# Fourth MoE layer of a fused MetaFormer: units in expert pairs, gelus of 1024 columns, outputs weighed and added per pair

## What was changed

Unit k is now, in each half of the layer (two chunks, 16 units), expert k % 16 // 2 on chunk 2 * (k // 16) + k % 2, so units 2p and 2p+1 share an expert and its bias. The eight PSUM banks become slices of one tensor. ScalarE waits for both units of a pair and applies each gelu to 1024 columns. The second product of a pair goes into the two halves of one output bank, with one bias matmul of 512 columns. VectorE multiplies that bank by the gates in place (512 columns) and adds it to the residual (512 columns); the last pair is added in two halves. Low halves stay one per unit. Chunks 0 and 1 are stored after 16 units, chunks 2 and 3 after the halves of the last pair.

```diff
+        psum = ctx.enter_context(nc.psum_tensor("psum", [P, 8 * 512], fp32))
+        bank = [psum[:, 512 * i:512 * i + 512] for i in range(8)]
...
+        def last_unit(k):
+            return k // 16, k % 16 // 2, 2 * (k // 16) + k % 2
...
-                sp.wait_ge(S["out_added"], added_before(3) + units[3] * (c + 1))
+                sp.wait_ge(S["out_added"], added_before(3) + (2 * units[3] if c < 2 else 4 * units[3] - 3 + c))
...
-                    for k in range(N):
+                    for k in range(0, N, 2):
                         n = first_unit[m] + k
-                        act.wait_ge(S["h_out"], n + 1)
+                        q, e, c = last_unit(k)
+                        act.wait_ge(S["h_out"], n + 2)
                         if n >= DEPTH:
-                            act.wait_ge(S["second_out"], n - DEPTH + 1)
+                            act.wait_ge(S["second_out"], n - DEPTH + 2)
                         for dst, done in ((g, "act_out"), (gh, "unit_high")):
-                            nc.scalar.activation(dst[:, n % DEPTH, :], bank[k % 4][:, :], ACT.Gelu,
-                                                 bias=K["b1_3"][:, k % units[m]:k % units[m] + 1],
-                                                 scale=1 / WSCALE).then_inc(S[done], 1)
+                            nc.scalar.activation(dst[:, n % DEPTH:n % DEPTH + 2, :].rearrange("p a c -> p (a c)"),
+                                                 psum[:, 512 * (k % 4):512 * (k % 4) + 1024], ACT.Gelu,
+                                                 bias=K["b1_3"][:, e:e + 1], scale=1 / WSCALE).then_inc(S[done], 2)
...
-                for t in range(4):
-                    x = 4 * c + t
-                    last = V.scalar_tensor_tensor(res[:, x, :], bank[4 + j % 4][:, 64 * t:64 * t + 64],
-                                                  rp[:, x, e:e + 1], res[:, x, :], ALU.mult, ALU.add)
-                last.then_inc(S["out_added"], 1)
...
+                def weigh(j):
+                    q, e, _ = last_unit(j)
+                    pair = bank[4 + j // 2 % 4].rearrange("p (t c) -> p t c", c=C)
+                    dve.wait_ge(S["second_out"], n0 + j + 2)
+                    V.tensor_tensor(pair, pair, bc(rp[:, 8 * q:8 * q + 8, e], C), ALU.mult).then_inc(S["last_weighed"], 1)
+
+                def add(j):
+                    q, e, _ = last_unit(j)
+                    pair = bank[4 + j // 2 % 4].rearrange("p (t c) -> p t c", c=C)
+                    dve.wait_ge(S["last_weighed"], j // 2 + 1)
+                    if j > 0:
+                        dve.wait_ge(S["out_added"], added_before(m) + j)
+                    parts = 2 if j == N - 2 else 1
+                    for part in range(parts):
+                        s = slice(8 // parts * part, 8 // parts * (part + 1))
+                        t = slice(8 * q + s.start, 8 * q + s.stop)
+                        V.tensor_tensor(res[:, t, :], pair[:, s, :], res[:, t, :], ALU.add)\
+                            .then_inc(S["out_added"], 2 // parts)
+
+                for k in range(0, N + 4, 2):
+                    if k >= 4:
+                        weigh(k - 4)
+                    if k < N:
+                        low_half(k)
+                    if k >= 4:
+                        add(k - 4)
...
-                    out_bank, at = (bank[4 + k // 2 % 4], 256 * (k % 2)) if m == 1 else (bank[4 + k % 4], 0)
-                    if m == 3 and k >= 4:
-                        pe.wait_ge(S["out_added"], added_before(m) + k - 3)
-                    if m == 1 and k >= 8 and k % 2 == 0:
+                    out_bank, at = bank[4 + k // 2 % 4], 256 * (k % 2)
+                    if k >= 8 and k % 2 == 0:
                         pe.wait_ge(S["out_added"], added_before(m) + k - 6)
-                    if m == 3:
-                        T.matmul(out_bank[:, 0:256], K["sel3_rows"][:, P * un:P * un + P],
-                                 b2both[:, :].unsqueeze(1).broadcast_to([P, 4, 64]),
+                    if m == 3 and k % 2 == 0:
+                        T.matmul(out_bank, K["sel3_rows"][:, P * un:P * un + P],
+                                 b2both[:, :].unsqueeze(1).broadcast_to([P, 8, 64]),
                                  start=True, stop=False, skip_group_check=True)
...
-                    for k in range(N + PLAIN_LAG - 1):
-                        if early_units <= k + ahead < N:
-                            first(k + ahead)
-                        if k >= PLAIN_LAG - 1:
-                            second(k - PLAIN_LAG + 1)
+                    for k in range(0, N + 2, 2):
+                        if k + 4 < N:
+                            first(k + 4)
+                            first(k + 5)
+                        if k >= 2:
+                            second(k - 2)
+                            second(k - 1)
```

More of the change, by code:

```diff
@@ L219, in metaformer @@
         DEPTH = 8
-        HIGH_LAG, LAG, PLAIN_LAG = 2, 5, 3
+        HIGH_LAG, LAG = 2, 5
         ring = DEPTH * 512
@@ L230, in metaformer @@
         b2both = sb("b2both", [P, 64], fp16)
-        bank = [ctx.enter_context(nc.psum_tensor(f"bank{i}", [P, 512], fp32)) for i in range(8)]
+        psum = ctx.enter_context(nc.psum_tensor("psum", [P, 8 * 512], fp32))
+        bank = [psum[:, 512 * i:512 * i + 512] for i in range(8)]
         loaded = {pk: sem("loaded_" + pk) for pk in packs}
@@ L240, in metaformer @@
             "logits_out sub_ready second_max tanh_ready exp_ready comb_ready comb_T comb_act comb_vec b2_ready "
-            "h_out act_out cb_out weighted out_added pair_weighed pair_folded routed b2_both acc_copied acc_T skip_added unit_high unit_low_vec unit_low_pool second_out acc_in "
+            "h_out act_out cb_out weighted out_added pair_weighed last_weighed pair_folded routed b2_both acc_copied acc_T skip_added unit_high unit_low_vec unit_low_pool second_out acc_in "
             "logit_product logit_summed value_product tap_row_summed kv1_out kv1_in shift_out shift_in att_sub att_exp mix_set mix_out pb_out pbias_in "
@@ L1100, in plain_units, with low_half @@
                 N, n0 = chunks * units[m], first_unit[m]
[L1101 to L1108, removed]
+                def low_half(k):
+                    n = n0 + k
+                    dve.wait_ge(S["unit_high"], added_before(m) + k + 1)
+                    V.tensor_tensor(gl[:, n % DEPTH, :], g[:, n % DEPTH, :], gh[:, n % DEPTH, :],
+                                    ALU.subtract).then_inc(S["unit_low_vec"], 1)
+                def weigh(j):
[22 more added lines that the diff above has]
+                        add(k - 4)
             def mix_weights():
@@ L1524, in first @@
                     n, c, un = n0 + k, k // U, k % U
+                    if m == 3:
+                        _, un, c = last_unit(k)
                     hb = 2 if cfg["swiglu"] else 4
```

## The computation

```python
def step(acc, params):
    w1, bb1, w2, bb2, we = params
    h = jax.nn.gelu(xf @ w1 + bb1, approximate=False)   # 64 -> 128
    y = h @ w2 + bb2                                    # 128 -> 64
    return (acc + we[:, None] * y, None)                # we: top-2 softmax weight, 0 elsewhere
out, _ = jax.lax.scan(step, jnp.zeros_like(xf), (W1, b1, W2, b2, cw.T))
```

## The kernel as it stood

| what | us |
|---|---|
| median time | 428.29 |
| the profiled execution's own time | 430.35 |
| its span in the profile | 428.5 |
| first gelu of the last MoE begins | 384.65 |
| last gelu of the last MoE ends | 421.68 |
| VectorE's last low half begins | 421.01 |
| VectorE's last 20 adds (L1020), from 421.61 to | 426.32 |
| TensorE, work of two units, from 396.45 to | 398.76 |
| of that, a pause for GpSimd's low half | 0.28 |
| last store, issue begins | 426.34 |

### Profiler output for the unedited kernel

How to read it: one execution, slowest core, us unless ns; L and a number is a source line. 1 busy time by engine, 2 the same in 40 slices (tenths; PEclk the granted TensorE clock), 3 DMA queues, 4 the chain that set the end, 5 groups by cost and what they waited for, 6 DMA issues and landing times. The chain is left out here.

```text
span 428.5 us, 8865 instructions
## 1 busy us (share of the span) xinstructions
PE 343.9 (80%) x3314; PEld 199.0 (46%) x3314; DVE 363.9 (85%) x1238; ACT 211.3 (49%) x396; POOL 118.8 (28%) x126
## 2 busy tenths in 40 slices
PE   6889869879887597999999888910889696199994
PEld 3356424436574342666666554700334231046663
DVE  4987887799997786899999997788867978778997
ACT  2683555232103234888887683500364353049993
POOL 4000020200000002888888680000000027404542
PEclk9998989999999688999999999965889985589998
DMA  8900000000000000000000000000000001000000
GB/s 327 409 23 2 2 2 0 2 1 0 2 0 2 1 2 0 2 3 3 2 2 2 2 4 2 0 1 0 2 1 2 0 8 26 17 2 2 14 15 26
DMA packets 3226, 9.73 MB, mean 23 GB/s; under 512 B 624, under 2 KB 1392, under 8 KB 3056
## 3 DMA queue, kind: packets, MB, share of 16 engines
q1 hardware_dynamic: 1520, 5.23, 3.1%
q10 hardware_dynamic: 1152, 3.42, 2.0%
q0 software_dynamic: 512, 0.53, 0.7%
HBM read 8.63 MB, written 0.52 MB: 21 GB/s over the span
## 5 line engine op out<-in xcount | busy, mean ns | idle before, releaser
L369 POOL TENSOR_TENSOR kvx_mem<-kvx_mem 128x512 f16<-128x512 f32 x64 | 74.4, 1164 | 98.8 <-ACT kvx_mem L515 98.8
L1472 PE MATMUL bank<-xs 128*128 128x512 f16 x149 | 42.4, 447 | 36.6 <-DVE bst L701 35.1
L1567 PE MATMUL bank<-w_high,kvx_mem 128*128 128x64 f16 x768 | 60.0, 193 | 3.9 <-POOL kvx_mem L369 1.6
L1567 PEld LDWEIGHTS bank<-w_high,kvx_mem 128*128 128x128 f16 x768 | 52.6, 98 | 15.8 <-POOL kvx_mem L379 2.7
L1567 PE MATMUL bank<-w_low,kvx_mem 128*128 128x64 f16 x768 | 59.9, 193 | 0.0
L1536 PE MATMUL bank<-xs,w_high 128*128 128x512 f16 x128 | 50.2, 392 | 8.0 <-DVE kvx_mem L1074 4.5
L1567 PEld LDWEIGHTS bank<-w_low,kvx_mem 128*128 128x128 f16 x768 | 49.3, 98 | 7.3
L1537 PE MATMUL bank<-xs,w_low 128*128 128x512 f16 x128 | 49.9, 390 | 0.0
L510 ACT ACTIVATE kvx_mem<-bank 128x512 f32<-128x512 f32 x64 | 38.1, 597 | 21.3 <-PE bank L1537 21.3
L1074 DVE SCALAR_TENSOR_TENSOR kvx_mem<-kvx_mem,bank 128x512 f32<-128x512 f32 x64 | 43.6, 683 | 5.8 <-ACT kvx_mem L510 4.7
L1472 PEld LDWEIGHTS bank<-xs 128*128 128x128 f16 x149 | 16.1, 112 | 60.6 <-DVE bst L701 36.8
(11 more groups left out here) (351 smaller groups left out, 741.3 us busy)
## 6 DMA issues: line engine op xcount, KB each, us to landing
kvx_mem<-in_m SPq DMA_DIRECT2D x1, 2560.0 KB, 13.1
pack_l<-in_l ACTq DMA_DIRECT2D x1, 898.5 KB, 18.4
kvx_mem<-in_m SPq DMA_DIRECT2D x1, 768.0 KB, 18.5
pack_l<-in_l SPq DMA_DIRECT2D x1, 586.5 KB, 14.8
pack_x<-in_x SPq DMA_DIRECT2D x2, 256.0 KB, 4.4
pack_half<-in_half ACTq DMA_DIRECT2D x1, 512.0 KB, 12.4
pack_c<-in_c ACTq DMA_DIRECT2D x1, 512.0 KB, 14.7
kvx_mem<-in_m ACTq DMA_DIRECT2D x2, 256.0 KB, 17.4
```

The lines of the kernel that those rows point to most:

```text
L369: nc.gpsimd.tensor_tensor(gl[:, n % DEPTH, :], gw[:, n % DEPTH, :], gh[:, n % DEPTH, :], ALU.subtract).then_inc(S["unit_low_pool"], 1)
L1472: T.matmul(bank[unused][:, :], xs[:, 0:P], xs[:, 0:512], start=True, stop=True)
L1567: mm = T.matmul(out_bank[:, at + 64 * t:at + 64 * t + 64], part[:, n % DEPTH, P * t:P * t + P], w[f"w2_{m}"][:, 64 * un:64 * un + 64], sta ...
```

## Measured

Faster: a run takes 0.93% less time than it did.

The changed kernel takes 424.95 us as the median of 13 runs (423.99 to 428.17). The kernel before took 430.19 us in the 13 runs made beside them (427.85 to 430.49). The ratio is 0.9907 (95% interval 0.9883 to 0.993): faster by 0.9%, about 4.0 us. The two medians lie 5.2 us apart, and more than the ratio says, because the runs of the kernel before fall into two groups (six from 427.85 to 429.06, seven from 430.19 to 430.49) and a median takes one of them; so neither its median of 430.19 nor the 428.29 of its first three runs is the figure to subtract from, and the size is taken from the ratio.

A forecast was written before the change was run, and what follows sets the result against it. In the last MoE, ScalarE and VectorE were taken to share the limit, with TensorE becoming or sharing it after the change. Sum: 428.3 - 4.5 (gelus) - 1.6 (tail) + 0.6 (waits) = 422.8 us, range 421.3 to 425.3.

The forecast's parts named there:

- the pace: Last MoE, per pair of units: ScalarE's new 2.0 us, TensorE 2.03 us; waits between engines may make it 2.1 us.
- the tail: Last MoE, after the last gelu: 3.0 us remain instead of 4.6, 1.6 us saved.
- ScalarE: right, slightly under: Last MoE's gelus: 32 of 1024 columns take about 32.5 us instead of 37.0, 4.5 us saved.
- The rival, that a gelu over two banks costs twice one over a single bank: Last MoE's gelus: widening them gains nothing, only the tail is saved, 426.7 us; no separate chance given.
- VectorE within the stage: Last MoE: weighing, add and low half take about 1.9 us per pair instead of 2.3, under ScalarE.
- toll: Last MoE: TensorE becomes or shares the limit; 0.6 us taken back for waits between the engines.
- The strongest way to slower: Last MoE: coarser handovers cost TensorE its full clock, giving 430 us; slower by over 0.5% had chance 0.05.
- carries no backlog: VectorE in the last MoE: at about 1.9 us per pair it falls under ScalarE and does not lag behind.

## Looking back

### Why the prediction was right about the pace and wrong about the tail

**The main cause.** The kernel became faster by 0.9% (ratio 0.9907) because ScalarE's 64 gelus of 512 columns, 37.03 us without a pause, became 32 gelus of 1024, 32.15 us without a pause. With the gelus alone put back to 512 columns the kernel took 429.92 us, ratio 1.0002 to the kernel before. That gain showed only because VectorE's work per pair was cut as well: with the wide gelus kept and the outputs added again by eight instructions of 64 columns, the gelus still took 32.15 us, but the last add came 9.16 us after the last gelu instead of 5.17, and the ratio was 0.9989. The change is one gain with a condition, not two gains.

**ScalarE: right, slightly under.** The step split a gelu into a cost per column and a fixed part, and forecast 32.5 us for the gelus, 4.5 saved; the trace has 32.15 and 4.88. Its 0.79 ns per column came from the durations of two other instructions, of 256 and 1024 columns. By the pace of the gelus themselves it is 0.83 ns, and 0.15 us are fixed. The Trainium skill, ScalarE: Activation LUTs, section "What ACT_TABLE_LOAD costs", gives about 280 ns + 0.833 ns per column for an activation whose bias is a pointer operand with one value per partition, as here, and an overlap of about 93 ns back to back. An estimate from that page is 614 ns and 1040 ns between gelus of 512 and 1024 columns. The slope agrees with the traces (0.83 ns); the fixed part measured is 0.15 us (579 ns less 512 columns), not 187 ns, and the measurement decides.

**The rival, that a gelu over two banks costs twice one over a single bank, fell.** One came every 1.005 us, against 0.579 for one bank.

**VectorE within the stage: the work right, one wait not seen.** The step said that a weighing, an add and a low half take about 1.9 us and fall under ScalarE. The first two measured 697 and 679 ns, close to the 693 and 691 of the same shapes in the second MoE. The low half rose from 690 to 821 ns. It reads two tensors in SBUF (one fp32, one fp16) while GpSimd does the same for the odd unit, and in the last 14 of the 16 pairs it starts inside GpSimd's and ends 0.54 to 0.55 us after it. In the kernel before, each unit had gelus of its own: GpSimd's ran from 396.30 to 397.46 and VectorE's started at 397.48. In the changed kernel one gelu releases both; GpSimd starts at once, and VectorE, after a weighing, some 0.85 us later. With GpSimd's low halves cut to 64 columns VectorE's took 683 ns. One gelu for both is not needed for the collision: with the gelus back at 512 columns, the two low halves were released by different gelus, and VectorE's took 1156 ns. The Trainium skill, SBUF — State Buffer, section "SBUF: two separate sides", calls the port pair that the two engines share an exclusive lock: the one that starts first keeps it for its whole instruction, and VectorE takes part in that with two inputs in SBUF. The traces agree, down to the weighing with one of its inputs in PSUM, which ran inside GpSimd's instruction in its usual 0.70 us. The pace did not suffer: it was 2.01 us per pair with and without the wait.

**TensorE: work right, toll not paid.** The step counted 2.03 us of matmuls per pair, called TensorE the limit or a sharer of it, and took back 0.6 us for waits between the engines. The pace was 2.01 us and ScalarE never paused. From pair 3 to pair 15 (of 0 to 15) TensorE began a pair's hidden layer every 2.013 us (387.57 to 411.73), and ScalarE finished a pair every 2.004 us over the same twelve steps (387.52 to 411.57). Each pair's hidden layer was complete before its gelu began, by 0.81 us in pair 3 and by 0.56 in pair 15. So ScalarE set the time of the gelus, and TensorE was slower by a hair and lived on a head start. The strongest way to slower, the clock falling for want of slack, did not happen: the granted clock was 1.00 through the stage. The bar of 6.00 of 6 us would not have shown slack: with the gelus back at 512 columns it also read 6.00, while TensorE stood 0.28 us of every 2.31 us pair.

**The tail: the step that failed.** It said that 3.0 us remain after the last gelu (GpSimd's low half 1.2, last products 0.4, weighing and add 1.4) in place of 4.6, so that 1.6 are saved. Measured were 5.17 in place of 4.64: 0.53 lost, an error of 2.1 us. Three things were missing. VectorE's loop runs two pairs behind the gelus, so weighings and adds of pairs 13 and 14 stand ahead of the last pair: 0.93 us, shown by cutting them to 64 columns, which left 4.24. The even unit's low half is held up by GpSimd's: 0.55. And the last products take 0.96 with the handovers, not 0.4: 24 of the pair's 32 small products wait for that low half, since TensorE takes the even unit first. The last two sizes are read from the timeline of the kernel with those two pairs cut short, and not tested one by one; with GpSimd's low halves cut to 64 columns and the lag left in place, the tail shrank by 0.34 us only. The step said that VectorE "carries no backlog". That was judged by rate, while the lag is written into the order of the loop.

**The sum.** Forecast: 4.5 + 1.6 - 0.6 = 5.5 us off, 422.8. Measured: 4.88 - 0.53 - 0.16 = 4.19 off, the last term being the stretch behind the last add. Two stores now start there, 0.38 us apart, where there was one; that they cause the 0.16 was not tested. By the ratio it is 424.3 on the base of 428.29; 424.95 was measured where the kernel before ran at 430.19. The direction was right, and the size about a third too large. That it came so near is in part luck: the tail was 2.1 us worse than forecast, and 0.6 us of waits that never came and 0.4 us more from the gelus made up for nearly half of that.

**What stays open.** No run made ScalarE or TensorE faster still. From 2.004 and 2.013 us a pair one would expect a faster ScalarE alone to gain next to nothing, as TensorE would hold it; that is argued, not shown.

### What to carry to other kernels

When two engines are each full at nearly the same pace, widening the instructions of one may show nothing: here the wide gelus alone, and the wide weighing and adding alone, each gave a ratio of 1.00, both together 0.991. Look for the lag as well as the rate: an engine that a deep ring lets fall behind shows no pause anywhere, only a block of work after the others are done. And write out the tail instruction by instruction, in program order, with every instruction that stands ahead of the last one; a coarser unit of handover can make links of that chain longer (here 24 products waited for one low half).

### What the runs showed of the hardware that was not expected

- VectorE's subtraction of two tensors in SBUF (512 columns, fp32 less fp16) took 683 to 690 ns on average where it did not meet GpSimd's. It took 821, 857 and 1156 ns in three kernels where, from the third pair on, it started inside GpSimd's subtraction, and ended 0.54 to 0.55 us after GpSimd's end each time. The profile books the wait as VectorE busy, so a bar at 6.00 of 6 us hid on average 0.14 to 0.47 us of standing still per pair.
- It works the other way too. Where VectorE's came 0.02 us earlier (385.66 against 385.68, the first pair of the kernel after), GpSimd's took 1.68 us instead of 1.16 and ended 1.01 us after VectorE's.
- Fused multiply-adds of 64 columns went through every 0.19 us in unbroken runs of eight (1.61 us for eight). In the kernel before, where VectorE waited for its own last add after every four, one group of four began 0.97 us after the other (422.56 and 423.53, nothing between them), 0.24 us each.
